# Value projection in sixteen 32-column matmuls, scores terms taken in turn, and another order of the steps

### Which function is being tuned?

```python
def _attend(q, k, v):                      # 16 heads of HD = 8
    attn = jnp.einsum('bhnd,bhsd->bhns', q, k) * SCALE
    attn = jax.nn.softmax(attn, axis=-1)
    o = jnp.einsum('bhns,bhsd->bhnd', attn, v)
    return o.transpose(0, 2, 1, 3).reshape(B, N, D)

# L0: x += g_sa * (_attend(q, k, v of _ln(x)*(1+sc)+sh) @ W);  x += _attend(x, context) @ W;  x += g_ff * mlp(_ln(x)...)
# L1: x += _attend(q of ada_ln(x), k, v of ada_ln(context)) @ Wp
# L2: as L0, with other weights and a normed context
# L3: x += sigmoid(gate) * (sum over 3 experts of router_prob * expert(combined) @ out_w + out_b)
```

### What does the change do?

Three things change. In the step v, the two matmuls of 128 by 128 become sixteen that each have 32 tokens as the stationary side and the 64 weight columns of the even or odd heads as the moving side; they write the four 32-partition parts of one bank so that the even heads land on partitions 0 to 63 and the odd on 64 to 127, and ScalarE moves them out in two activations of 64 partitions by 256 elements. In the step scores, the bf16 and float32 matmuls alternate, four and four, by sequence. SEQUENCE and HALVES are other strings: the same steps in another total order, with another assignment of PSUM halves.

```diff
 SEQUENCE = (
     "f2102012200f0f20023f01012210f23014f2311430f42102f01031f02022f10022f30231f23310f40231f11043f00240f413"
-    "20f13010f2141355423332142035504215312250135522010025311222041115324111235423444352340253554501335405"
...
+    "20f13010f2141535423332140030524131200014221031444202124403455411034555305422201430321503415302443310"
...
 HALVES = (
-    "0011000010000011111100000011000001111110011100000111110011100000111111000000001100111100000110000000"
...
+    "0011000010000011111001111110011100100001111100111100110000110000011111111100011000000111000001111110"
...
                         dst = to_a.slot()
-                        for t in range(2):
-                            mm = nc.tensor.matmul(dst[:, t * D:(t + 1) * D], src[:, 2 * t:2 * t + 2, :], w(arg["wv"][0], 0, arg["wv"][1]),
-                                                  start=True, stop=True)
+                        wv = w(arg["wv"][0], 0, arg["wv"][1]).rearrange("p (n r c) -> p n r c", r=2, c=HD)
+                        for tb in range(GROUP):
+                            for pair in range(2):
+                                for half in range(2):
+                                    at = SEQ * pair + 32 * half
+                                    mm = nc.tensor.matmul(dst[at:at + 32, tb * SEQ:(tb + 1) * SEQ], src[:, tb, 32 * half:32 * half + 32],
+                                                          wv[:, :, pair, :], start=True, stop=True)
                         mm.then_inc(a_filled, 1)
...
-
                         for tb in range(GROUP):
                             for g in range(TURNS):
                                 part = slice(32 * g, 32 * g + 32)
                                 nc.tensor.matmul(halves[HALF_OF[n]][:, g, tb * D:(tb + 1) * D], of_keys[part, 2 * tb:2 * tb + 2, :], low[s][part, :],
-                                                 start=tb == 0, stop=False)
-                        for tb in range(GROUP):
+                                                 start=True, stop=False)
                             for g in range(TURNS):
                                 part = slice(32 * g, 32 * g + 32)
                                 mm = nc.tensor.matmul(halves[HALF_OF[n]][:, g, tb * D:(tb + 1) * D], k_heads[s][part, tb, :, :], q_heads[s][part, tb, :, :],
-                                                      start=False, stop=tb == GROUP - 1)
+                                                      start=False, stop=True)
...
-                        src = banks.take()[:, 0:TOK].rearrange("p (t n r d) -> p t n r d", t=2, r=2, d=HD)
-                        dst = v_heads[s].rearrange("p (t b n) c -> p t b n c", t=2, b=2)
-                        for b in range(2):
-                            for pair in range(2):
-                                m = nc.scalar.activation(dst[SEQ * pair:SEQ * (pair + 1), :, b, :, HD * pair:HD * (pair + 1)],
-                                                         src[SEQ * b:SEQ * (b + 1), :, :, pair, :], ACT.Identity)
+                        src = banks.take()
+                        for pair in range(2):
+                            part = slice(SEQ * pair, SEQ * (pair + 1))
+                            m = nc.scalar.activation(v_heads[s][part, :, HD * pair:HD * (pair + 1)],
+                                                     src[part, 0:TOK].rearrange("p (n d) -> p n d", d=HD), ACT.Identity)
                         m.then_inc(a_emptied, 1)
```

More of the change, by code:

```diff
@@ L186 @@
     "f2102012200f0f20023f01012210f23014f2311430f42102f01031f02022f10022f30231f23310f40231f11043f00240f413"
-    "20f13010f2141355423332142035504215312250135522010025311222041115324111235423444352340253554501335405"
-    "3533014204133320240112540412505142200014231044132011150124554425014442150420554305252000543222105420"
-    "2111305135421105402534340325040125435240442330243205340221050540152043013504204551304255024324403215"
-    "0003021100010433310400543150021235504105212435504200521443005142522212402112205440122310024542002115"
@@ new lines @@
+    "4200304102344152140352140154220555214540321504220504310022051351023152011552050542354022521200455240"
+    "3152412555404230054134504210125144023505410211254124021053321020340220054423000200502450213555200015"
+    "4241253302245342112014020221222230053422211552004112254305224120255314031352353130210530021345105122"
+    "2112523015521254115421411203120452511132211024430125435321150131452300422132035222451024325040325435"
+    "4130032111153205444214424224410244522310044422354455554525043552140325544313355323353354332130255314"
@@ new lines @@
+    "3522240153321534244415014335324141532111550254011102345014021043210042431421534230233315032244310123"
+    "4215032415204011235041320124402322420342255034152022542224053522403255344220543322021340053440155340"
+    "4510024503011451201142301434015400514044521010554222005421325001142002502354000001431540215001432540"
+    "1343514003254422035524533215405314223501422453144013251042514224135000052330112152015511011425311120"
+    "3532441111224441324411244110325530444321240124534003425041203401115411250513543501222041522245130213"
@@ new lines @@
+    "4442014400525511555055542154524351324551102245051123015021341024234550410234510234104231200441243154"
+    "3013544233504311315033321331134255033452051521005332220522305001232203250222503335123052541205421032"
+    "2153001423501451140333233145150503412300231444201435551035201540045220243501250440001500505510035311"
+    "0034551413445152341321451000152130310231521431233102122311211400315511143524100352551144212523514222"
+    "5041310154420513323404005041024510432024334130411421145344225444445421403104441552014310404203502210"
@@ new lines @@
+    "0541135304312054333144231135042300052403510222513122240521153402144033555124430551530401233045510240"
+    "0021043223501245021351420312443010201421500014521404325053412543145522403445315033341133533133435413"
+    "2311520215553221550142003320232022512522150032214501212423315042212043501402315504112503254434253335"
+    "1222332401553024513004325514502054140300004532400143214254313121010411220313211005102330514330305431"
+    "1140552214353012120541415152412243551443201324504523004105403240513552524034111254510451453224443125"
@@ new lines @@
+    "0442434445304441222045210043351342204551344503245110042020252031224500033505241035210534332051534415"
+    "1202134051354415243010341202554015550021034255533155430223555410243254153504115213354205354324130231"
+    "1344513405104445304035145503140315531521353330152431333401214515332443312245024324355013425043315204"
+    "3552100425153451120513554003533100444115044433501140345010540135104104355000011000354135440554135540"
+    "0011111122331135144000131105044000145034311554313050435114055114350000514015330414454301150131501031"
@@ L216 @@
+    "4140134440013014505305103350003551031513335001531501530553013150013311103513533100550135350311530001"
+    "3011550130133113013100330110330010301131011135103130130313100333013311340130101100101330100051501010"
+    "000110000010141331111110011151"
 )
 HALVES = (
-    "0011000010000011111100000011000001111110011100000111110011100000111111000000001100111100000110000000"
-    "0000000011111110011000110000111100001100000011001111100011110000111111000001111100000011111000001111"
-    "0011000111000011000011110000000011111100000110000000000111000000001111000110000000110001100000000011"
@@ L221 @@
-    "00001100001111000000"
+    "0011000010000011111001111110011100100001111100111100110000110000011111111100011000000111000001111110"
+    "0000011100000011111110000011100111110000110000110011110011000001100011110011000001110000011000011111"
+    "1110011000000111100000011100110011000001110000011001000000011111100000110001110000011100111111110011"
+    "00011101110011100011"
 )
```

### Where does the old version spend its time?

How to read it: one execution, slowest core, us unless ns; L and a number is a source line. 1 busy time by engine, 2 the same in 40 slices (tenths; PEclk the granted TensorE clock), 3 DMA queues, 4 the chain that set the end, 5 groups by cost and what they waited for, 6 DMA issues and landing times.

```text
span 1742.4 us, 74100 instructions
## 1 busy us (share of the span) xinstructions
PE 1634.0 (94%) x31141; PEld 1399.5 (80%) x31141; DVE 1472.5 (85%) x3120; ACT 1470.7 (84%) x3869; POOL 807.4 (46%) x1751
## 2 busy tenths in 40 slices
PE   5998899999999999999999989999999999999997
PEld 4777788888778888887888878888788888778886
DVE  5899988878999788889889879988888888898864
ACT  4687889888888888988898879988989888788996
POOL 5344354545444454544455445544544545353532
PEclk9999999999999999999999999999999999999999
DMA  7000000010000001000000010000001010000000
GB/s 234 3 22 9 15 12 24 17 42 27 3 15 18 23 18 29 27 15 9 24 18 24 18 29 18 21 18 18 25 9 33 15 27 15 24 15 3 12 2 17
DMA packets 57783, 41.21 MB, mean 24 GB/s; under 512 B 13552, under 2 KB 56176, under 8 KB 57328
## 3 DMA queue, kind: packets, MB, share of 16 engines
q1 hardware_dynamic: 57456, 36.46, 7.1%
HBM read 31.99 MB, written 4.46 MB: 21 GB/s over the span
## 4 chain that ended last, share of the span: by engine, by line
PE 56%; ACT 29%; DVE 8%; issue 3%; SPq 1%; DMA 1%; POOL 1%; DVEq 0%; ACTq 0%; POOLq 0%
PE half L1023 8%; ACT pT L1340 8%; PE half L897 6%; PE half L940 5%; PE half L925 5%; PE half L968 5%; ACT v_cols L1324 4%; PE half L958 4%; PE half L1032 4%; ACT k_heads L1315 3%; PE half L774 3%; ACT pT L1375 3%; PE half L951 3%; DVE top L1170 2%; PE half L873 2%
## 5 line engine op out<-in xcount | busy, mean ns | idle before, releaser
L1170 DVE TENSOR_REDUCE top<-half 128x32 f32<-128x2048 f32 x160 | 365.7, 2285 | 43.8 <-PE half L897 42.2
L1340 ACT ACTIVATE pT<-half 128x512 f32<-128x512 f32 x640 | 329.9, 603 | 68.4 <-PE half L925 67.0
L743 POOL TENSOR_TENSOR top<-top 128x32 f32<-128x32 f32 x160 | 39.5, 247 | 418.5 <-DVE top L1170 418.2
L1375 ACT ACTIVATE pT<-half,mod 128x64 f32<-128x64 f32 x896 | 196.9, 339 | 28.7 <-PE half L1023 27.0
L723 POOL TENSOR_SCALAR shifted<-stats 128x2 f32<-128x2 f32 x256 | 50.2, 196 | 343.9 <-DVE stats L1137 336.8
L897 PE MATMUL half<-k_heads,q_heads 32*128 32x128 f32 x5120 | 188.9, 282 | 11.3 <-ACT pT L1340 2.6
L725 POOL TENSOR_TENSOR rstd<-shifted,minus_halves 128x2 f32<-128x2 f32 x256 | 183.7, 718 | 21.3
L940 PE MATMUL half<-pT,v_cols 128*32 128x64 f32 x10240 | 177.9, 220 | 13.7 <-ACT pT L1340 7.9
L940 PEld LDWEIGHTS half<-pT,v_cols 128*32 128x32 f32 x10240 | 152.6, 110 | 47.1 <-issue 35.0
L925 PE MATMUL half<-q_heads,k_heads 32*128 32x128 f32 x5120 | 184.7, 278 | 6.0 <-issue 5.9
L897 PEld LDWEIGHTS half<-k_heads,q_heads 32*128 32x128 f32 x5120 | 162.3, 188 | 34.2 <-issue 14.8
(11 more groups left out here) (150 smaller groups left out, 3781.6 us busy)
## 6 DMA issues: line engine op xcount, KB each, us to landing
gates<-gate_store SPq DMA_DIRECT2D x128, 128.0 KB, 3.0
x_rows<-x SPq DMA_DIRECT2D x32, 128.0 KB, 2.9
c_rows<-context SPq DMA_DIRECT2D x32, 128.0 KB, 2.2
out<-n_rows SPq DMA_DIRECT2D x32, 128.0 KB, 1.9
w_sb<-weights SPq DMA_DIRECT2D x1, 1856.0 KB, 7.5
w_sb<-weights SPq DMA_DIRECT2D x2, 512.0 KB, 6.4
logit_bias<-logit_store SPq DMA_DIRECT2D x64, 1.5 KB, 3.5
row_sb<-rows SPq DMA_DIRECT2D x1, 769.5 KB, 8.1
```

Of the source, the lines that this page charges most:

```text
L1170: nc.vector.tensor_reduce(top[s][:, :, 0, :], halves[HALF_OF[n]][:, :, :].rearrange("p g (c k) -> p g c k", k=SEQ), AX.X, ALU.max).then_in ...
L1340: nc.scalar.activation(turn_cols[s][:, g, :], halves[HALF_OF[n]][:, g, :], ACT.Exp, scale=ATT_SCALE).then_inc(scores_read, 1)
L1375: m = nc.scalar.activation(dst, src[:, at], ACT.Silu, bias=mod[s][:, k, tb:tb + 1])
```

### What were the times without the change?

| | before |
|---|---|
| median of 3 runs | 1743.79 us (1742.12 to 1744.22) |
| profiled execution: own time, span | 1744.22 us, 1742.4 us |
| TensorE matmul (PE) busy | 1634.0 us, 94%, 31141 instructions |
| TensorE weight load (PEld) busy | 1399.5 us, 80% |
| VectorE (DVE) busy | 1472.5 us, 85% |
| ScalarE (ACT) busy | 1470.7 us, 84%, 3869 instructions |
| GpSimd (POOL) busy | 807.4 us, 46% |
| chain that ended last, by engine | PE 56%, ACT 29%, DVE 8%, issue 3% |
| granted TensorE clock, mean | 0.995 |

### What was expected?

The prediction took TensorE to bound the kernel where the change acts. It summed 1744 + 10 (projection) + 16 (type switches) - 20 (ScalarE's eviction) to about 1750 us, between 1722 and 1778.

### Did it help?

Change in run time: +1.0%.

The kernel after takes 1762.1 us (median, 1758.89 to 1766.29), the kernel before, beside it, 1744.01 us: 1.0104 times as long, with a 95% interval of 1.0078 to 1.0131. That is about 18 us slower. The profiled execution took 1759.24 us.

What follows compares the result with a forecast made beforehand.

Steps and rivals of the forecast that it cites:

- The new projection costs TensorE 0.07 us per attention, 10 us in all: Step v: 32 records at the values step's pace take 0.52 us, not 0.45, in each of 160 attentions.
- ScalarE does 51 us less: Eviction of the values: four activations of 274 ns become two of about 391 ns, 125 us instead of 176.
- 20 us of it shows: Of the 70 us of the chain on ScalarE's eviction of the values, the same share goes, about 20 us.
- Six more switches of type, a quarter of 67 us, 16 us on the path: Scores step, 160 attentions: float32 tails of 0.07 us cost 67 us if all laid bare; a quarter, 16 us, was taken.
- busy share of 94%: TensorE, busy for 94% of the span, was taken to bound the kernel where the change acts.
- The order is left at zero: New order of steps: its moved table loads and waits between streams could not be priced; zero, with a wider range.

### Why the prediction had the way right and the size too small

The forecast was 1750 us, 6 us slower, within 1722 to 1778; the time is 1762.1 us, 18 us slower. The direction held, but the sum was a third of what was measured, and its terms were wrong in ways that partly cancelled.

**The main cause.** The 18 us have two parts of about equal size. Alternating bf16 and float32 matmuls costs 7 us done alone (1.0049 of the kernel before) and 9 us on top of the rest (1.0104 against 1.0050 with it undone). The new order of steps together with the sixteen small projections costs the other 9 us (1.0050), though the small projections alone, in the old order, gain 3 us (0.998) and the new order alone loses 5 us (1.0027). What the pair adds is TensorE standing still for its own instructions: idle time that the profile puts down to issue, to no engine and no transfer, is 45 us with both, where each part alone has 26 and 21 us and the kernel before 21.5.

| changed in the kernel before | time, as a ratio | TensorE busy, us | idle, us | of it issue, us | 192 records in under 2 us |
|---|---|---|---|---|---|
| nothing | 1 | 1634.0 | 108 | 21.5 | 10 |
| scores terms alternate | 1.0049 | 1657.1 | 95 | 17 | 4 |
| order | 1.0027 | 1642.9 | 103 | 21 | 8 |
| sixteen small projections | 0.998 | 1647.1 | 93 | 26 | 12 |
| order and sixteen small | 1.0050 | 1640.0 | 109 | 45 | 28 |
| order and eight of 128 by 64 | 0.9999 | 1651.5 | 93 | 34 | 14 |
| all three (the kernel after) | 1.0104 | 1657.2 | 100 | 44 | 25 |

The last column says how often TensorE ran through 192 of its instructions in under 2 us just ahead of the place where a new packet of 256 instructions is needed. In the kernel after, 41 of 42 stalls come at exactly that place in the count of its instructions, and 40 of 42 end 1.1 to 1.7 us after such a packet has arrived; a packet takes 1.1 us itself. So the stalls are waits for instructions, and they need two things: steps with many small matmuls, and an order that sets such steps side by side. Eight projection matmuls for sixteen took 11 us off the idle time put down to issue and 9 us off the time.

**"The new projection costs TensorE 0.07 us per attention, 10 us in all": wrong in its reading.** It took 1.03 us for 64 records of the values step as a rate. That time held one change of tile shape of about 0.1 us; the rate is 0.92 us, and 32 records take 0.45 us, exactly what the two large matmuls took. The price of the form is the change of shape at its edges: 207 more in the old order, where TensorE is 13 us busier; 15 more in the new one, and then the stalls instead.

**"ScalarE does 51 us less": right, 52 us measured (175.7 to 123.3 us). "20 us of it shows": right as a mechanism.** With the small projections alone TensorE's idle time ended by ScalarE fell by 19 us and its idle time as a whole by 16 us, which paid for the 13 us of added work with 3 us to spare. The prediction's two terms for this part, 10 us more and 20 us less, make a gain of 10 us; the gain was 3.

**"Six more switches of type, a quarter of 67 us, 16 us on the path": the form was wrong, and the size about twice what was measured.** Only the return from bf16 to float32 costs, three more per step and not six; each costs 0.05 us: 1.18 us with one run of each, 1.23 with two, 1.34 with four. That is 0.16 us in each of 160 attentions, 26 us of TensorE work. Of these only 7 to 9 us reached the time. With the alternation alone TensorE's idle time fell from 108 to 95 us, and 28% of the chain still lay on ScalarE. A busy share of 94% did not mean that every microsecond of TensorE is one of the span.

**"The order is left at zero": this is the term that failed.** It costs 5 us with the large projections (1.0027), in spite of 17 table loads of ScalarE fewer, and 12 us with the small ones (0.998 without it, 1.0050 with it), where it brings the stalls. The two parts that were priced come to about 4 us by their single runs (7 slower, 3 faster) where the sum had 6; that this small sum came out near is luck, as its terms were each off. One of the stalls in the kernel after, timeline of TensorE, and then busy time and granted clock (PEclk, the third value from the end) by stretch:

```profile
642.43 0.17 PE L1015 MATMUL half<-w_sb,nT 128*32 128x3 f32 x1
645.24 0.23 PE L1015 MATMUL half<-w_sb,nT 128*32 128x3 f32 x3 [2.64 <-issue]
...
645.48 1.90 PE L942 MATMUL half<-pT,v_cols 128*32 128x64 f32 x62
```

```profile
core 0: us, PE busy (x) PEld busy (x) DVE busy (x) ACT busy (x) POOL busy (x), PEclk, DMA share, GB/s
...
640.00:644.00 4.00, 2.60 (x111) 2.29 (x107) 3.34 (x6) 2.64 (x9) 0.51 (x2) 1.00 0.20 60
644.00:651.00 7.00, 5.76 (x133) 4.72 (x136) 3.60 (x10) 2.00 (x6) 0.19 (x1) 0.52 0.33 86
651.00:655.00 4.00, 4.00 (x56) 3.60 (x49) 2.26 (x7) 3.01 (x8) 1.10 (x3) 0.98 0.00 0
```

TensorE stopped for 2.64 us in the middle of the router's matmuls, with issue named. The trace has a packet of its instructions under way from 642.95 to 643.87, and TensorE went on 1.37 us after its end. From 644.3 us on it was granted half its clock, 1.2 GHz, and 62 records of the values step took 1.90 us where all 64 take 1.10. So such a stall can be paid more than once. The executions fit this: the mean granted clock is 0.991 after and 0.992 with order and small projections together, against 0.994 to 0.995 for the kernel before and for every other run, and among executions of the kernel after those at 0.987 to 0.990 took about 9 us longer than those at 0.994 to 0.996. But the clock is the smaller part of the loss: the profiled execution had 0.995, as the one of the kernel before had, and was still 15 us longer (1759.24 against 1744.22).

**What stays open.** The new order alone makes TensorE 9 us busier (1642.9 against 1634.0) with the same matmuls and fewer changes of shape, and its idle time 5 us shorter; these 5 us of loss were not traced to a step. Data transfers may lengthen some stalls: 17 of the 42 in the kernel after have a burst of 50 packets or more within them or in the 1 us ahead, about twice what chance would give; no run tested it. The alternation was not run with the small projections in the old order. The page "Runtime: NRT & Kernel Launch" of the Trainium skill, section Instruction fetch mechanics, calls the fetch hidden because the sequencer hands out instructions more slowly than they arrive. These traces do not agree where small matmuls stand side by side: 38 of the 44 us put down to issue in the kernel after are in the 42 stalls.

### What carries over to other kernels?

Read the price of a group of matmuls from start to start, once between groups of the same tile shape, once ahead of another shape and once behind one, so that the rate and the change of shape do not end up in one number. Keep matmuls of one type together inside a step, and count the returns to float32, not the instructions. Before small matmuls are set side by side to save changes of shape, count TensorE's instructions and look at its idle time put down to issue: here 256 instructions came in one packet, and TensorE stood still where it ran through some 190 of them in about 2 us. The same edit gained 3 us in one order, and in another the gain was gone (1.0050 with it, 1.0027 without), so a part and an order have to be tried together.

### What did the runs show of the hardware?

- Ahead of a change of TensorE's tile shape a group holds it 0.09 to 0.11 us longer: 0.45 against 0.54 us for the same four records of 128 by 128, 0.92 against 1.03 us for 64 records of 128 by 32. Behind a change a group can hold it longer as well: 0.43 against 0.54 us for two records of 128 by 256 behind one of 32 by 128.
- A run of float32 matmuls behind a run of bf16 ones costs 0.05 us more than one behind float32, within one tile shape (1.18, 1.23 and 1.34 us for one, two and four runs; 0.43 against 0.49 us for two records of 128 by 256).
- TensorE's instructions arrive in packets of 16384 bytes, one for 256 records of matmuls, weight loads and semaphores (64479 in 252 packets, 73443 in 287). A packet took 1.1 us, and where TensorE stood still for one it went on 1.1 to 1.7 us after its end (226 of 241 stalls in eight traces).
- Sixteen matmuls of 128 by 32 against 64 columns, over four column tiles, stream as fast as two of 128 by 128 against 128 columns (0.45 us both, ahead of a group of the same shape).
- ScalarE evicts 64 partitions by 256 elements in 385 ns and 64 by 128 in 274 ns, so half as many evictions of twice the length save 30% of the time.
